# Two attention blocks on one core: block 1 on scaled fp16 parts, x1 turned by DMA, GroupNorm on the data, x loaded once

### What is the reference?

```
# block 0
h = group_norm(x) * gn_w + gn_b              # 32 groups of 8 channels
q, k, v = Wq h + bq, Wk h + bk, Wv h + bv    # 256 x 1024 each
w = softmax(q^T k / 16)                      # 1024 x 1024
x1 = x + Wo (w v) + bo
# block 1
att_c = softmax(max(x1 x1^T) - x1 x1^T)      # 256 x 256, over channels
att_s = softmax((Wb x1 + bb)^T (Wc x1 + bc)) # 1024 x 1024, 32 channels
out = beta * att_c x1 + alpha * (Wd x1 + bd) att_s^T + 2 * x1
```

### Which lines change?

It does four things.

- Block 1 on scaled fp16 parts. x is multiplied by a power of two per batch (`x_scales`, step sF, from a bound on x1 that is made from GroupNorm's statistics, step bnd, and MX), so that x1's high and low parts fit f16; Wd, Wb and Wc get fixed powers of two (`fixed_scales`, step lS). FD, FBC, ATT and the channel softmax's product with x1 then take f16 parts. The scores' unit is undone in the exponential, so that each S2 tile's row maximum is multiplied by it on DVE (negmax_s). MX no longer waits for x1.
- x1 is turned by DMA. XT on PE, its high part on ACT and its low part on DVE go. SP has an order of its own with eight DMA transposes XD.b.c among the 64 of the pieces; ATT waits for them.
- GroupNorm is applied to the data: gain and offset per channel (step st1), x0n and xn on DVE, x0h and xnh on ACT straight from x. A, B and the biases need no gn_w and gn_b.
- x is loaded once, into four buffers, all by SP at the start: batch 0, then all weights and vectors, then batches 1, 2 and, when the four weights in its place are used, 3.

All four orders are new; SP_ORDER is added. In the new PE_ORDER the products of the weights stand before G.0.0, and MEAN.1 does too.

```
 PE_ORDER = """
-    G.0.0 BG W S0.0.0 S0.0.1 SV S0.0.2 S0.0.3 G.0.1 V.0.0 V.0.1 S0.0.4 S0.0.5 MEAN.1 S0.0.6 VAR.1 S0.0.7
-    O0.0.0x6 G.1.0 O0.0.0x2 S0.1.0 S0.1.1 O0.0.1x3 S0.1.2 O0.0.1x1 S0.1.3 MEAN.2 O0.0.1x4 V.1.0 V.1.1 FBC.0.0
+    BG MEAN.0 WO VAR.0 A B W MEAN.1 G.0.0 VAR.1 SV S0.0.0 S0.0.1 S0.0.2 S0.0.3 V.0.1 G.0.1 V.0.0 S0.0.4 S0.0.5
+    S0.0.6 S0.0.7 O0.0.0x3 MX.0 O0.0.0x2 G.1.0 O0.0.0x3 S0.1.0 S0.1.1 S0.1.2 O0.0.1x2 MEAN.2 S0.1.3 O0.0.1x4 VAR.2
...
 ACT_ORDER = """
+    hWO hA x0h.0.0 x0h.0.1 hB x0h.1.0 hW1 x0h.1.1 hG.0.0 exp0.0.0 a0.0.0 exp0.0.1 a0.0.1 exp0.0.2 hW2 hV.0.1
...
 DVE_ORDER = """
-    lG.0.0 lW bn.1 max0.0.0 max0.0.1 lS r0.0.0 max0.0.2 r0.0.1 b0.0.0 max0.0.3 b0.0.1 r0.0.2 lG.0.1 r0.0.3
+    bn.0 gb spread.0 gvar.0 st1.0 x0n.0.0 x0n.0.1 bn.1 x0n.1.0 x0l.0.1 lA x0l.0.0 lB x0n.1.1 spread.1 hb gvar.1 cb
+    lG.0.0 lS max0.0.0 st1.1 bnd.0 r0.0.0 xn.1.0 max0.0.1 max0.0.2 r0.0.1 b0.0.0 b0.0.1 max0.0.3 r0.0.2 bn.2 lV.0.1
...
-    fo.3.0.1 fo.3.1.1 fo.3.1.0
+    lFD.3.1 r2.3.7 b2.3.6 b2.3.7 fo.3.0.0 fo.3.0.1 fo.3.1.0 fo.3.1.1
...
 POOL_ORDER = """
+    rstd.0 x0l.1.0 x0l.1.1 rstd.1 xnl.1.0 xnl.1.1 x1l.0.0 x1l.0.1 rstd.2 xnl.2.0 xnl.2.1 rstd.3 x1l.1.0 x1l.1.1
+    st.0.0.0 xnl.3.0 xnl.3.1 x1l.2.0 st.0.1.0 x1l.2.1 x1l.3.0 st.0.1.1 st.2.0.1 st.0.0.1 st.1.0.1 st.2.1.0 st.1.1.0
+    st.3.0.1 st.3.0.0 st.2.1.1 st.2.0.0 st.1.1.1 st.1.0.0 st.3.1.0 st.3.1.1
+SP_ORDER = """
+    Tx11 XD.0.0 Tx1 XD.0.1 Tx13 XD.1.1 Tx1 XD.1.0 Tx16 XD.2.0 Tx2 XD.2.1 Tx9 XD.3.1 Tx1 XD.3.0 Tx10
...
-        d_w = [sb(f"d_w_{p}", [P, CH, C], f32r) for p in "hl"]
+        d_w = [sb(f"d_w_{p}", [P, CH, C], f16) for p in "hl"]
...
+        xs = [sb(f"x_{b}", [P, CH, N]) for b in range(BATCH)]
+        xn = sb("xn", [P, CH, N])
+        x1_parts = [sb(f"x1_parts_{n}", [P, CHUNKS, CH, 2, QC], f16) for n in range(2)]
+        xt = sb("xt", [P, CHUNKS, CH, 2, QT, P], f16)
...
             for m in range(CH):
-                sp.dma_start(x_in[:, m, :], x_dram[0, :, m, :]).then_inc(x0_loaded[m], 16)
+                sp.dma_start(xs[0][:, m, :], x_dram[0, :, m, :]).then_inc(x0_loaded[m], 16)
+            load_v(GN_W, gn_w, gn_loaded)
+            load_v(GN_B, gn_b, gn_loaded)
...
-            for m in range(CH):
-                sp.dma_start(x1s[0][:, m, :], x_dram[0, :, m, :]).then_inc(x1_loaded[0], 16)
+            load_x(1)
+            load_x(2)
+            for use in ("A", "B", "BG"):
+                s, used, _ = SCORE[use]
+                sp.wait_ge(score_full[s], used + 1)
+            sp.wait_ge(wot_turned, 1)
+            load_x(3)
...
+                    _, (b, c) = numbers(step)
+                    sp.wait_ge(x1_split[c], b + 1)
+                    if b:
+                        s, used, _ = SCORE[f"ATT.{b - 1}"]
+                        sp.wait_ge(score_full[s], used + 1)
+                    sp.dma_start_transpose(xt[:, c, :, :, :, :].rearrange("p m a t q -> p (m a t) q"),
+                                           x1_parts[b % 2][:, c, :, :, :].rearrange("p m a q -> p (m a q)"))\
+                        .then_inc(turned[c], 16)
...
+            def normalised(b, m, part):          # ACT: the high part
+                act.wait_ge(affine_made, b + 1)
+                return act.activation(xn_h[:, m, part], xs[b][:, m, part], ACT.Identity,
+                                      scale=stat[:, b, GAIN, m:m + 1], bias=stat[:, b, SHIFT, m:m + 1])
...
+                if kind(use) == "S2":            # DVE: the row maximum of a tile
+                    b = numbers(use)[1][0]
+                    link(last)
+                    last = dve.tensor_scalar(negmax_s[:, at], negmax[:, at], of_batch(b, SCORE_UNIT), None, ALU.mult)
...
             def channel_scores(use, b):
-                done(f"XT.{b}.0")
-                done(f"XT.{b}.1")
+                for c in range(CHUNKS):
+                    pe.wait_ge(turned[c], 16 * (b + 1))
...
-                        last = pe.matmul(ps[:, cols(m, QC)].rearrange("p (a d) -> p a d", d=C), xt[:, 0, t, cols(m)],
-                                         xt[:, :, t, :], start=(t == 0), stop=(t == NT - 1))
+                        c, u = t // QT, t % QT
+                        last = pe.matmul(ps[:, cols(m, QC)].rearrange("p (a k q) -> p a k q", a=2, k=CH), xt[:, c, m, 0, u, :],
+                                         xt[:, c, :, :, u, :].rearrange("p k a q -> p k a q"),
+                                         start=(t == 0), stop=(t == NT - 1))
```

More of the change, by code:

```diff
@@ L16 @@
 PIECE = 2.0 ** 15
[L18 removed]
+LEAST = 1e-25
+EXPONENT = 0x7F800000
+DEVIATION = 1.01 * (C // GROUPS * N) ** 0.5
 PE_ORDER = """
[L23 to L36 removed]
@@ L115 @@
 SUM = {s: n for n, s in enumerate(dict.fromkeys(s.split("x")[0] for s in PE_ORDER if s[0] == "O"))}
+XN_READ = {b: [s for s in PE_ORDER if kind(s) in ("G", "V", "S0") and int(s.split(".")[1]) == b][-1]
+           for b in range(BATCH)}
 def dual_attention_kernel(nc, x, gn_w, gn_b, wq, bq, wk, bk, wv, bv, wo, bo,
                           wb, bb, wc, bc, wd, bd, alpha, beta, out):
-    f32, f32r, f16 = mybir.dt.float32, mybir.dt.float32r, mybir.dt.float16
+    f32, f32r, f16, u32 = mybir.dt.float32, mybir.dt.float32r, mybir.dt.float16, mybir.dt.uint32
     ALU = mybir.AluOpType
@@ L492, in _ @@
                     high(et_h[:, :, :], rows_of(ps[:, 0:QC])).then_inc(score_staged[s], 1)
-                elif name == "xnh":
+                elif name == "xb":
                     b, m = n
-                    act.wait_ge(xn_made, xn_count(b, m))
-                    for use in (f"S0.{b - 1}.7", f"V.{b - 1}.1"):
-                        full(use)
-                    high(xn_h[:, m, :], x_in[:, m, :]).then_inc(xn_high, 1)
+                    act.wait_ge(x_scaled, b + 1)
+                    if b:
+                        act.wait_ge(xn_made, CH * (b - 1) + m + 1)
+                    else:
+                        act.wait_ge(xn0_made, CH * CHUNKS)
+                    act.activation(xs[b][:, m, :], xs[b][:, m, :], ACT.Identity, scale=of_batch(b, S),
+                                   bias=of_batch(b, S_C0 + m)).then_inc(x_biased, 1)
@@ L816, in product, with x1_of @@
                 return pe.matmul(dst, lhs[1], rhs[0], start=False, stop=stop)
+            def x1_of(b, c, k, part):
+                return [x1_parts[b % 2][:, c, k, piece, part] for piece in range(2)]
             def group_average(ps, src):
@@ L826, in weight_product, with bias_product @@
                 return last
[L828 removed]
+            def bias_product(ps, w, v):
                 for m in range(CH):
[L830 to L833 removed]
+                    for oh in range(CH):
+                        last = pe.matmul(ps[:, m:m + 1], w[:, oh, cols(m)], vecs[:, v, oh:oh + 1],
+                                         start=(oh == 0), stop=(oh == CH - 1))
                 return last
```

970 lines of the change are left out of this document (503 added, 467 removed).

### Where does the old version spend its time?

How to read it: one execution, slowest core, us unless ns; L and a number is a source line. 1 busy time by engine, 2 the same in 40 slices (tenths; PEclk the granted TensorE clock), 3 DMA queues, 4 the chain that set the end, 5 groups by cost and what they waited for, 6 DMA issues and landing times.

```text
span 432.8 us, 5686 instructions
## 1 busy us (share of the span) xinstructions
PE 414.9 (96%) x2090; PEld 282.2 (65%) x2090; DVE 308.0 (71%) x476; ACT 242.5 (56%) x324; POOL 53.8 (12%) x51
## 2 busy tenths in 40 slices
PE   1999999999999999999999999999998999999994
PEld 1788856676778565767867656667764665676552
DVE  3487878578889689875867887664485989888511
ACT  1567663556774656674547765634555777856300
POOL 1400053010000810010100521020010200000000
PEclk9989999999999999999999999999999999999998
DMA  8445469360063597552592468650058764567741
GB/s 236 133 160 91 92 87 218 72 123 2 0 123 73 105 237 145 102 96 48 122 220 48 78 119 177 115 97 2 0 142 151 145 120 78 97 145 130 163 98 48
DMA packets 140395, 48.02 MB, mean 111 GB/s; under 512 B 135824, under 2 KB 137296, under 8 KB 140368
## 3 DMA queue, kind: packets, MB, share of 16 engines
q1 hardware_dynamic: 136400, 36.52, 45.1%
q0 software_dynamic: 2144, 7.34, 5.2%
q10 hardware_dynamic: 1824, 3.80, 3.1%
HBM read 9.90 MB, written 4.19 MB: 33 GB/s over the span
## 4 chain that ended last, share of the span: by engine, by line
PE 87%; DMA 4%; DVE 3%; ACT 3%; issue 2%; SPq 0%; POOLq 0%; POOL 0%; ACTq 0%; DVEq 0%
PE sum_ps L814 13%; PE sum_ps L815 13%; PE sum_ps L816 13%; PE score_ps L814 13%; PE score_ps L816 12%; PE score_ps L815 12%; PE score_ps L968 3%; PE score_ps L939 3%; DMA x<-in_x_dram 2%; DMA x<-in_L_conv_wo_dram 2%; PE score_ps L949 2%; ACT exps L432 1%; PE score_ps L824 1%; DVE g_l L540 1%; PE score_ps L976 1%
## 5 line engine op out<-in xcount | busy, mean ns | idle before, releaser
L432 ACT ACTIVATE exps<-score_ps,negmax 128x1024 f32<-128x1024 f32 x64 | 71.2, 1113 | 73.6 <-DVE negmax L673 56.8
L689 DVE SCALAR_TENSOR_TENSOR pieces<-exps,recip,pieces 128x1024 f16<-128x1024 f32 x64 | 87.0, 1366 | 19.6 <-ACT pieces L442 19.4
L673 DVE TENSOR_REDUCE negmax<-score_ps 128x1 f32<-128x1024 f32 x64 | 77.6, 1217 | 16.5 <-PE score_ps L816 13.0
L442 ACT ACTIVATE pieces<-exps,recip 128x1024 f16<-128x1024 f32 x64 | 72.4, 1142 | 20.0 <-DMA land<-pieces 11.3
L814 PE MATMUL score_ps<-xn_h,g_h 128*128 128x512 f32 x128 | 53.4, 417 | 1.1 <-DVE fd_l L712 0.7
L815 PE MATMUL score_ps<-xn_l,g_h 128*128 128x512 f32 x128 | 50.7, 396 | 0.0
L816 PE MATMUL score_ps<-xn_h,g_l 128*128 128x512 f32 x128 | 50.6, 396 | 0.0
L814 PE MATMUL sum_ps<-land,fd_h 128*128 128x512 f16 x128 | 48.8, 381 | 0.0
L814 PE MATMUL sum_ps<-land,v_h 128*128 128x512 f16 x128 | 48.8, 381 | 0.0
L815 PE MATMUL sum_ps<-land,fd_h 128*128 128x512 f16 x128 | 48.5, 379 | 0.0
L816 PE MATMUL sum_ps<-land,fd_l 128*128 128x512 f16 x128 | 48.5, 379 | 0.0
(11 more groups left out here) (169 smaller groups left out, 760.3 us busy)
## 6 DMA issues: line engine op xcount, KB each, us to landing
out_dram<-x POOLq DMA_DIRECT2D x16, 256.0 KB, 2.8
x<-in_x_dram ACTq DMA_DIRECT2D x6, 512.0 KB, 5.2
x_in<-in_x_dram POOLq DMA_DIRECT2D x6, 512.0 KB, 5.8
x_in<-in_x_dram SPq DMA_DIRECT2D x2, 512.0 KB, 4.4
x<-in_x_dram SPq DMA_DIRECT2D x2, 512.0 KB, 4.5
land<-pieces SPq DMA_TRANSPOSE x64, 4.4
x<-in_L_conv_wk_dram ACTq DMA_DIRECT2D x1, 256.0 KB, 4.0
x<-in_L_conv_wo_dram SPq DMA_DIRECT2D x1, 256.0 KB, 7.6
```

Of the source, the lines that this page charges most:

```text
L432: act.activation(exps[:, n % 2, :], score_ps[s][:, :], ACT.Exp, bias=negmax[:, n % RING:n % RING + 1], scale=1.0, accum_out=rowsum[:, n % ...
L442: act.activation(pieces[:, n % 2, 0, :], exps[:, n % 2, :], ACT.Copy, scale=recip[:, n % RING:n % RING + 1]).then_inc(high_piece, 1)
L673: dve.tensor_reduce(negmax[:, n % RING:n % RING + 1], score_ps[s][:, :], AX.X, ALU.max, negate=True)\
L689: dve.scalar_tensor_tensor(pieces[:, n % 2, 1, :], exps[:, n % 2, :], recip[:, n % RING:n % RING + 1], pieces[:, n % 2, 0, :], ALU.mult, A ...
```

### How fast was the old version?

| | us |
|---|---|
| median of three runs | 433.22 |
| profiled execution, span from first to last instruction | 432.8 |
| PE busy | 414.9 |
| DVE busy | 308.0 |
| ACT busy | 242.5 |
| POOL busy | 53.8 |

### What was predicted before the run?

TensorE (PE) was taken as the bound, busy 414.9 of 432.8 us. 432.8 - 7.0 - 5.6 + 3.5 - 0.9 + 0 - 0.5 = 422.3 us of span, plus 0.4 gives 422.7; range 417 to 429.5.

### Faster or slower?

Change in run time: -3.1%.

| | us | ratio to before |
|---|---|---|
| before, median of 4 runs | 433.47 (432.46 to 434.20) | |
| after, median of 4 runs | 420.25 (419.86 to 420.90) | 0.9693, 95% [0.9661, 0.9725] |
| predicted | 422.7 (417.0 to 429.5) | |
| span of the profiled execution, before and after | 432.8 and 418.1 | |

The change makes the kernel 13.2 us faster. The page first, busy times and chain, beside the earlier trace rows; DVE is as busy as before, as forecast, though of 15 us less.

The account below looks back on a forecast made before the run.

Parts of the forecast that it names:

- XT, -7.0: PE's 8 blocks of 8 transposes of x1 go, saving 7.0 us; the DMA transposes replacing them cost nothing.
- rival (c): Turns of x1 hold SP's queue, pieces come up to 4.6 us late, PE loses 14.4 us: 437; 5%.
- f16, -5.6: Block 1's matmuls (FD, head of O2, ATT, FBC) get faster in f16: 5.6 us together, bounds 0 and 6.5.
- Rival (a): Block 1's f16 matmuls get no faster, only the transposes go: 428.3 us; 12%.
- The start, +3.5: First score tile begins at 27.4 us, 3.5 later, as DVE's bn.1 needs x of batch 1; bounds 0 and +6.
- rival (b): The start costs nothing, because x of batch 1 is there early or bn.1 finds it: 419.2 us; 10%.
- Moved ahead, -0.9: PE's bound on the weights and statistics of batch 1 (0.46 + 0.45 us) move before the first score tile: -0.9 us.
- Stalls, 0: PE's stalls stay 4.0 us, new small ones eating what loading x once gives back; bounds 2 and 8.
- The end, -0.5: With DVE taking half m=0 first after the last PE work, the last store is issued some 0.5 us earlier.
- the 0.4 us added to the span: The median of the runs, 433.22, lies 0.4 above the profiled span, so 422.3 of span becomes 422.7.
- Rival (d): New orders stall more, DVE late at the score slots, mostly early (34.8 of 34 us busy): 431 to 433; 11%.
- distance near 390: Sign: PE's distance from the first score tile to its last matmul is near 390 us; above 396 means wrong.

Follow-up runs that it names:

- e4: The changed kernel with two further half-size DMA transposes into an unread tile behind each turn of x1 on SP's queue: 426.61 us, ratio 0.9816.
- e2: The kernel before with f16 block 1 parts and x1 turned by eight DMA transposes on SP, its other orders and loads kept: 452.9 us, ratio 1.0425.
- e7: The kernel before with f16 parts and DMA turns in its old orders, three turns placed 1 or 2 tiles earlier on SP: 428.01 us, ratio 0.9873.
- e1: The kernel before with only block 1's parts in f16, without scales; turns on PE, orders, loads and start as before: 430.02 us, ratio 0.9900.
- e6: The changed kernel without the 32 small DVE operations negmax_s, with plain scale 1.0 in block 1's exponentials: 419.50 us, ratio 0.9692.
- e12_after_again: The changed kernel itself, unaltered, measured again on another chip: 420.90 us (418.51 to 421.33), ratio 0.9693.
- e3: The changed kernel with batch 1's statistics moved behind the fixed scales on DVE and the first score tiles on PE: 425.28 us, ratio 0.9778.
- e9: The changed kernel with MEAN.0 and VAR.0 ahead of BG, batch 1's x loaded before wd, G.0.0 ahead of B, W, VAR.1: 428.70 us, ratio 0.9867.

### Why was the prediction right, and what in it was not?

**XT, -7.0.** Measured -6.93 in PE's distances. That the turns by DMA cost nothing was right of the changed kernel, where PE waits for none of them and e4 shows room behind them. The reason given, their place in the queues, is right too: e2 and e7 show the same turns cost 25 us more or less by the place of three of them. The rival (c) is thus real as a mechanism, and its price was too low. It lets the pieces' turns come 4.6 us late each; what decides is the other direction, that a turn of x1 waits behind pieces whose tiles don't exist yet, and ATT with it, 9 to 11 us at a time.

**f16, -5.6.** FD took 2.54 to 2.63 us and the head of O2 2.60, as predicted. The real sum, freed of the border effect, is about 5.5 by e1 (3.5 of distance and 2.1 that the profile lost otherwise), the term. Rival (a) falls. By the Trainium skill (TensorE: Matmul & The Clock Gate, Back-to-back issue gap) 256 columns cost 109 ns; the trace agrees for f16: 24 x 0.109 = 2.62. The rule names no type, and fp32r doesn't follow it here, with 0.227 to 0.233 for 512 columns and 0.120 for 256. By it alone no block would have gained anything, FD neither; the 2.1 us that the prediction gives FD by it sets its 109 ns against the measured 120 of fp32r.

**The start, +3.5.** Measured +4.7, and +3.5 and +4.6 in the other two profiles; rival (b) falls. The wait of DVE for x of batch 1 was there, 2.04 us, at the predicted place. BG ahead of MEAN.0 came on top, 1.5 us, the case that I had kept for the upper bound. G ran at full clock in two of the three, where I had charged 0.8 for half of it.

**Moved ahead, -0.9.** Measured -1.6 for MEAN, VAR, SV and the turns together; without the wait of 0.66 us that the table puts there, -1.0.

**Stalls, 0.** This is the term with the largest error. PE's waits behind the start of the first score tile sum to 2.9 us before and to 0.95 in each of the three profiles of the changed kernel, 2.0 less; the forecast lets new small stalls eat what the loads give back. They did not come. e6 shows that DVE's load does not set the time, since 6.8 us off it change nothing; that the new orders put its work where PE covers it is my reading. e7 bounds what those orders are worth: with f16 and the DMA turns in the orders of before it stands at 428.0, the changed kernel on the same chip at 419.0. The 9 us between hold the single load of x, the data-side GroupNorm and the orders together; I have not taken these apart.

**S0, not in the forecast.** -2.08, of which about 1.5 is the clock: the first score tile ran at 1.2 GHz before and at 2.4 in the first profile after. That is not the change's doing in every execution. In e12_after_again it ran at half the clock again (S0 92.01, distance 385.75 us), and the stretch from 24 to 30 us had 0.78.

**The end, -0.5.** Measured -0.6.

**The sum.** On the spans the forecast is -10.5 us and the measured change -14.7. XT, f16, the moved steps and the end hold; the waits (-2.0) and the first tile's clock (-1.5) were not in it, and the start cost 1.2 more. That leaves 1.9 us, which lie in small distances between blocks and which I can't place. The time was only 2.4 us off because of a second error in the other direction: the 0.4 us added to the span. In every execution on record that has both, the time is 1.7 to 2.0 us above the span (419.87 and 418.1 in the first profile after). By this the profiled execution of before took some 434.5 us (an estimate), 1 us over its median, and the spans overstate the change, 14.7 for 13.2. That these errors partly cancelled is luck.

**Rival (d)** was wrong of the changed kernel, whose opening shows no wait for a slot (DVE busy 29.86 of 34 us where the rival has 34.8), and right of its neighbours: e3, and e9 with its second stall, leave PE waiting for exponentials behind the first score tiles; e3 lost 4 us and e9 8, of which 3.1 is the wait for POOL. The forecast "distance near 390" was 384 to 386.

### What carries over to other kernels?

A DMA transpose that takes PE work away is free only as long as its place in the issuing queue is right: lay its issue beside the time at which its input is ready, and look at what stands before it that depends on later work. When a block's first tile is to come earlier, ask what empties the slots behind it; an engine that reaches the first tile early and then waits has lost twice, by the wait and by the clock after it. Price a change of type by whole stretches, not by blocks, when neighbours of another type are recorded with another distance.

### What did the runs show of the hardware that I had not expected?

- Waits of PE of 1.5 us and more were mostly followed by matmuls at half rate: behind 1.8 us 0.43 us between starts for 0.217 (e1, eight of them, 1.7 us lost), behind 9.1 us ATT in 5.7 us for 3.5 (e2), behind 3.1 us a stretch of 6 us at a mean clock of 0.58 (e9). So a stall costs its own length and 1.5 to 3 us more. It is not certain: in the changed kernel G ran at full rate behind waits of 1.2 and 1.9 us, and at half rate for eight matmuls behind one of 2.2 (e12_after_again; for six in e4 and e6, whose start is the same).
- The same kernel ran its first score tile at 2.4 GHz in one execution and at 1.2 in another (28.61 us: 0.23 between starts; e12_after_again: 0.43), with the same order in front of it. The wait in front of it doesn't decide it either: it was 1.1 us in the first and 2.0 in the second, but 2.0 in e4 and e6 too, which ran the tile at 0.23. Differences of 1 to 2 us in a start are therefore not to be read from one profile.
- f16 x1 parts also made POOL's low part faster: 2.27 us for 1024 columns a partition (2.16 in e7) where the fp32r one took 2.70. It was not on the path.
